# Shifting the shared expert's groups by half a group against the recurrence that hides them

## The edit

The shared expert now has nine groups (`NS`): steps 0 to 3, then seven groups of eight steps that begin at step 4, then steps 60 to 63. The two outer ones are 256 columns wide. The first half group's first layer begins at step 5, as soon as steps 0 to 3 are summed, and its second layer at step 6; its chunks 4 to 7 stand at steps 8 to 11, and from step 12 the next group follows. After step 63, four chunks of the eighth group and eight half-width chunks are left. The first weights are loaded in the order that this needs (`FIRST_PIECES`), and the pieces of the first routed expert are split at steps 12 to 19, before at 8 to 15. TensorE reads the bounds of the routed groups among the last chunks (`BOUNDS_AT`); the product that lists the batches stands at chunk 5 of the rest, before at 4; the output of the last group but one is added behind the first gather, before ahead of it. GpSimd's sums for the gate are put off to fit, and VectorE's write of a new state waits for the sum of one step earlier (`x1_sum`, `s - 1` in place of `s`).

```diff
-POS_AT, LIST_AT = 2, 4
+NS = NG + 1
+POS_AT, LIST_AT = 2, 5
+FIRST_PIECES = [0, 2, 4, 1, 3, 5, 6, 7]
+BOUNDS_AT = {9: (0, 1), 10: (2, 3), 11: (4,)}
+        def steps_of(q):
+            if isinstance(q, int) and q in (0, NS - 1):
+                return slice(0, QT) if q == 0 else slice(T - QT, T)
+            return bass.ds(q * GT - QT, GT)
+        def width(q):
+            return (QT if isinstance(q, int) and q in (0, NS - 1) else GT) * B
+        def chunk_at(g, i):
+            return (g - 1, i + QT) if i < QT else (g, i - QT)
+        def first_chunks(i):
+            return {QT + 1: [0, 1], QT + 2: [2], QT + 3: [3]}.get(i, [])
...
 # ScalarE, after piece_high(i) of steps 0 to 7; VectorE has the like with split_lo
+                for j in first_chunks(i):
+                    gelu_chunk(0, j, E, width(0), j < 2)
-            for i in range(GT):
-                tanh(GT + i, i, i // QT)
-                gelu_chunk(0, i, E, 512, i < 2)
-                piece_high(NP + i)
+            for s in range(GT, 2 * GT + QT):
+                i = s % GT
+                q, j = chunk_at(s // GT, i)
+                tanh(s, i, i // QT)
+                gelu_chunk(q, j, E, width(q))
+                if s >= GT + QT:
+                    piece_high(s - QT)
...
 # VectorE, cell
-                    dve.wait_ge(x1_sum, s)
+                    dve.wait_ge(x1_sum, s - 1)
...
 # VectorE, the gate
-            shared_out(NG - 2, yp)
             dve.wait_ge(list_mm, 1)
...
             gather_first()
+            shared_out(NS - 2, yp)
...
 # TensorE
-            def steps(g, filler, carry, last_group=False):
+            def steps(g, last_group=False):
+                head = g if isinstance(g, int) and g < 2 else None
...
-                    f = g - 1
-                    if filler and i:
-                        layer1(f, i, w_of(0), group_src(f), 512, not carry and i < 2)
+                    q, j = chunk_at(g, i)
+                    if head == 0:
+                        if i == QT + 1:
+                            pe.wait_ge(x1_done, QT)
+                            pe.wait_ge(piece_done, 2)
+                        for j in first_chunks(i):
+                            layer1(0, j, w_of(0), group_src(0), width(0), j < 2)
+                    elif j:
+                        if head == 1 and i == 0:
+                            pe.wait_ge(piece_done, 6)
+                        layer1(q, j, w_of(0), group_src(q), width(q))
...
-                    if filler:
-                        if i == 0:
-                            pe.wait_ge(x1_done, g * GT)
-                            layer1(f, i, w_of(0), group_src(f), 512, not carry)
...
+                    if head != 0 and j == 0:
+                        pe.wait_ge(x1_done, g * GT + QT)
+                        layer1(q, j, w_of(0), group_src(q), width(q))
...
+                    if i < QT + 2:
+                        layer2(g - 1, i + 2, w_of(0), y0, width(g - 1))
+                    else:
+                        if i == QT + 2 and head != 0:
+                            pe.wait_ge(y_read, g)
+                        layer2(g, i - QT - 2, w_of(0), y0, width(g))
...
-            f = NG - 1
-            pe.wait_ge(x1_done, T)
-            for j in range(NCH):
-                layer1(f, j, w_of(0), group_src(f), 512)
...
+            for c in range(T - QT, NS * NCH):
+                q, j = c // NCH, c - T + QT
+                if q == NS - 1:
+                    pe.wait_ge(x1_done, T)
+                layer1(q, c % NCH, w_of(0), group_src(q), width(q))
+                if j in BOUNDS_AT:
+                    sv += group_bounds(pe, BOUNDS_AT[j])
...
-            sv = group_bounds(pe)
```

More of the change, by code:

```diff
@@ L204, in raw_of, with group_bounds, piece_at @@
             return g_f[:, j % 2, 0:n]
-        def group_bounds(eng):
+        def group_bounds(eng, which=range(E + 1)):
             eng.wait_ge(starts_done, 1)
-            return [eng.value_load(starts[0:1, e:e + 1], min_val=0, max_val=MAXG) for e in range(E + 1)]
+            return [eng.value_load(starts[0:1, e:e + 1], min_val=0, max_val=MAXG) for e in which]
         def y_bank(r):
             return [zy[:, bass.ds(((r + 1) % 2) * K + 2 + k, 1), :].rearrange("p i n -> p (i n)") for k in range(K)]
+        def steps_of(q):
[8 more added lines that the diff above has]
+            return {QT + 1: [0, 1], QT + 2: [2], QT + 3: [3]}.get(i, [])
+        def piece_at(n):
+            c = FIRST_PIECES[n] if n < NP else n % NP
+            return slice(c * PIECE, (c + 1) * PIECE)
         def pieces_at(j):
@@ L316, in _ @@
             pool.wait_ge(s_x2, 16)
-            for i in range(GT):
+            put_off = [[i] for i in range(QT)] + [[GT + i, GT + QT + i] for i in range(QT)] + [[QT + i, 2 * GT + i] for i in range(QT)]
+            nth = 0
+            for i in range(GT + QT):
                 split_x(2 * GT + i, i + 1)
                 add_h(GT + i, i)
-                add_seg(i, 2 * i + 1)
-                add_seg(GT + i, 2 * i + 2)
-            with pool.Fori(2, NG - 1) as g:
+                for s in put_off[i]:
+                    nth += 1
+                    add_seg(s, nth)
+            for i in range(QT, GT):
+                split_x(3 * GT + i, GT + i + 1)
+                add_h(2 * GT + i, i)
+                add_seg(2 * GT + i, 2 * GT + i + 1)
+            with pool.Fori(3, NG - 1) as g:
                 for i in range(GT):
@@ L468, in _ @@
                                 act.wait_ge(piece_done, (q + 2) * NP)
-                            gelu_chunk(r + NG, j, e, n, keep=True)
+                            gelu_chunk(r + NS, j, e, n, keep=True)
         @block.vector
@@ L524, in shared_out @@
                 dve.wait_ge(l2_done, (g + 1) * NCH)
-                dve.wait_ge(x1_done, (g + 1) * GT)
+                dve.wait_ge(x1_done, T if isinstance(g, int) and g == NS - 1 else g * GT + QT)
                 for k in range(K):
-                    a = acc[:, k, bass.ds(g * GT, GT), :].rearrange("p t b -> p (t b)")
-                    last = dve.scalar_tensor_tensor(out=a, in0=y[k], scalar=par[:, S_B2 + E * K + k:S_B2 + E * K + k + 1],
+                    a = acc[:, k, steps_of(g), :].rearrange("p t b -> p (t b)")
+                    last = dve.scalar_tensor_tensor(out=a, in0=y[k][:, 0:width(g)], scalar=par[:, S_B2 + E * K + k:S_B2 + E * K + k + 1],
                                                     in1=a, op0=ALU.add, op1=ALU.add)
@@ L572, in _ @@
             for i in range(GT):
-                cell(i, i, i == 0)
+                cell(i, i, i < 2)
                 piece_low(i)
[L575 to L579, removed]
+                for j in first_chunks(i):
+                    split_lo(0, j, width(0))
+            for s in range(GT, 2 * GT + QT):
+                i = s % GT
+                q, j = chunk_at(s // GT, i)
+                if s == GT + QT + 2:
+                    dve.wait_ge(seg_done, QT + 1)
+                    shared_out(0, yp)
+                cell(s, i)
+                split_lo(q, j, width(q))
+                if s >= GT + QT:
+                    piece_low(s - QT)
+            for i in range(QT, GT):
+                q, j = chunk_at(2, i)
+                if i == QT + 2:
+                    dve.wait_ge(seg_done, 2 * GT + QT + 1)
+                    shared_out(1, yp)
+                cell(2 * GT + i, i)
+                split_lo(q, j, width(q))
+            with dve.Fori(3, NG) as g:
                 for i in range(GT):
-                    if i == 2:
-                        dve.wait_ge(seg_done, g * GT + 1)
-                        shared_out(g - 2, yp)
+                    q, j = chunk_at(g, i)
+                    if i == QT + 2:
+                        dve.wait_ge(seg_done, g * GT - QT + 1)
+                        shared_out(g - 1, yp)
                     cell(g * GT + i, i)
-                    split_lo(g - 1, i, 512)
+                    split_lo(q, j, width(q))
             def gate_means():
@@ L775, in _ @@
             n0 = PER[0] * TOKS[ORDER[1]]
[L776 to L779, removed]
+            dve.wait_ge(glo_done, NS * NCH)
+            split_lo(NS, 0, n0)
+            shared_out(NS - 1, y_last)
+            dve.wait_ge(y_read, NS)
             dve.sem_inc(add_done, WIDE + 1)
-            split_lo(NG, 1, n0)
+            split_lo(NS, 1, n0)
             dve.wait_ge(weight_mm, 1)
@@ L792, in _ @@
                         for j in range(2, NCH):
-                            split_lo(r + NG, j, n, keep)
+                            split_lo(r + NS, j, n, keep)
                             if slots_at(q, PER[q], j - 2):
@@ L808, in _ @@
                     with dve.If(r + 1 < sv[q + 1]):
-                        split_lo(r + NG + 1, 0, n, keep)
+                        split_lo(r + NS + 1, 0, n, keep)
                         weigh(r, q)
-                        split_lo(r + NG + 1, 1, n, keep)
+                        split_lo(r + NS + 1, 1, n, keep)
                     with dve.Else():
```

(39 more changed lines are left out.)

87 lines of the change are left out of this document (40 added, 47 removed).

## The program it belongs to

```python
def step(h, xt):                       # 64 steps, h: [64, 256], weight: [512, 512]
    m = jnp.concatenate([xt, h], axis=-1) @ weight + bias
    g = jax.nn.sigmoid(m[:, :256] + 1.0)
    h_new = g * h + (1.0 - g) * jnp.tanh(m[:, 256:])
    return (h_new, h_new)
x = x + ys                             # the states of all steps: [64 batches, 64 steps, 256]
...
gate_logits = jnp.concatenate([full_agg, hp_agg, wp_agg], axis=-1) @ gate_w + gate_b   # means over the steps
...                                    # scale and shift, softmax, top 2 of 4, normalized: w_be
for e in range(4):                     # 256 -> 1024 -> 256
    y = jax.nn.gelu(x @ ew1[e] + eb1[e], approximate=True) @ ew2[e] + eb2[e]
    out = out + w_be[:, e][:, None, None] * mask[e][None, :, None] * y
shared = jax.nn.gelu(x @ sw1 + sb1, approximate=True) @ sw2 + sb2
return x + out + shared
```

## Baseline

| what | value |
|---|---|
| time, median of 3 runs | 665.14 us (664.55 to 665.2) |
| the profiled execution: its own time, its span | 663.72 us, 661.7 us |
| busy: TensorE, VectorE, ScalarE, GpSimd | 641.8, 410.4, 311.5, 254.1 us |
| granted TensorE clock, mean | 0.997 |
| TensorE busy from 0 to 20 us | 15.35 of 20.00 us |
| TensorE busy from 20 to 50 us, in stretches of 5 us | 4.11, 2.99, 4.11, 3.83, 4.25, 4.06 us |
| VectorE busy in the same stretches | 3.84, 3.98, 3.81, 4.11, 3.93, 4.67 us |
| TensorE busy from 50 to 320 us | 269.74 of 270.00 us |
| TensorE busy from 320 to 330, 330 to 340, 340 to 350 us | 10.00, 9.65, 9.51 us |
| TensorE busy from 350 to 640 us | 290.00 of 290.00 us |
| TensorE busy from 640 us to the end | 14.16 of 22.00 us |

### Its profile

One profiled execution on the slowest core, in us unless ns is written; L12 is line 12 of the kernel. 1 busy time (PEld: TensorE's weight loads), 2 busy tenths in 40 slices (PEclk: granted clock), 3 DMA queues, 4 the chain that ended last, 5 costly groups with the idle time before them and its releaser, 6 DMA issues.

```text
span 661.7 us, 16380 instructions
## 1 busy us (share of the span) xinstructions
PE 641.8 (97%) x5732; PEld 551.6 (83%) x5732; DVE 410.4 (62%) x941; ACT 311.5 (47%) x521; POOL 254.1 (38%) x510
## 2 busy tenths in 40 slices
PE   7789999999999999999999999999999999999995
PEld 4678888888888888888778888888888899999995
DVE  5788865665656666577776644554456785555554
ACT  5444443434443344344546544444446664554460
POOL 1477654454454545333434333123311443311300
PEclk9999999999999999999999999999999999999998
DMA  7521100000000000000002100000001320000006
GB/s 264 200 67 49 51 16 2 0 0 0 0 0 0 0 0 0 0 2 2 0 1 81 48 0 0 0 0 0 0 0 58 93 60 0 0 0 0 0 1 255
DMA packets 7748, 20.71 MB, mean 31 GB/s; under 512 B 800, under 2 KB 1056, under 8 KB 7200
## 3 DMA queue, kind: packets, MB, share of 16 engines
q1 hardware_dynamic: 7424, 19.59, 8.8%
q10 hardware_dynamic: 288, 0.64, 0.3%
HBM read 16.03 MB, written 4.19 MB: 31 GB/s over the span
## 4 chain that ended last, share of the span: by engine, by line
PE 92%; DVE 3%; ACT 1%; DMA 1%; issue 1%; POOL 1%; DVEq 0%; SPq 0%; ACTq 0%
PE zy L825 55%; PE hp L825 37%; DMA acc<-in_x 1%; DVE d_t L511 1%; ACT uc L374 1%; DVE d_t L509 0%; DVE h_b L514 0%; DVE acc L770 0%; DVE y_all L651 0%; DVE y_all L698 0%; POOL x_hl L276 0%; ACT zy L369 0%; DVE w_buf L492 0%; DVE gs L633 0%; DVEq L770 0%
## 5 line engine op out<-in xcount | busy, mean ns | idle before, releaser
L485 DVE TENSOR_TENSOR g_lo<-g_f,g_hi 128x512 fp32r<-128x512 f32 (+1 forms) x168 | 125.2, 745 | 162.7 <-ACT g_hi L393 160.5
L825 PE MATMUL zy<-g_hi,w_buf 128*128 128x512 f32 (+1 forms) x704 | 184.6, 384 | 0.0
L393 ACT ACTIVATE g_hi<-g_f 128x512 fp32r<-128x512 f32 (+1 forms) x176 | 108.4, 616 | 152.2 <-PE zy L825 152.1
L386 ACT ACTIVATE g_f<-hp,first 128x512 f32<-128x512 f32 (+2 forms) x180 | 120.9, 672 | 120.8 <-PE hp L825 115.9
L825 PE MATMUL hp<-shared_buf,w_buf 128*128 (+1 forms) x720 | 173.6, 376 | 0.5 <-issue 0.5
L825 PEld LDWEIGHTS hp<-shared_buf,w_buf 128*128 128x128 f32 x720 | 135.0, 188 | 19.9 <-issue 1.1
L825 PEld LDWEIGHTS zy<-g_hi,w_buf 128*128 128x128 f32 x704 | 129.3, 188 | 19.7
L825 PEld LDWEIGHTS zy<-h_b,y_all 128*128 128x128 bf16 x3072 | 93.7, 98 | 25.3 <-issue 14.8
L825 PE MATMUL zy<-h_b,y_all 128*128 128x64 bf16 x3072 | 102.3, 193 | 8.2 <-DVE h_b L514 7.7
L825 PE MATMUL zy<-g_lo,w_buf 128*128 128x512 f32 (+1 forms) x352 | 106.0, 382 | 0.0
L825 PE MATMUL hp<-x_hl,w_buf 128*128 (+1 forms) x384 | 103.3, 404 | 1.0 <-POOL x_hl L276 1.0
(11 more groups left out here) (126 smaller groups left out, 438.0 us busy)
## 6 DMA issues: line engine op xcount, KB each, us to landing
stage<-in_w_exp SPq DMA_DIRECT2D x40, 256.0 KB, 2.9
out_y<-acc SPq DMA_DIRECT2D x2, 1376.0 KB, 4.7
acc<-in_x SPq DMA_DIRECT2D x1, 2048.0 KB, 8.2
acc<-in_x SPq DMA_DIRECT2D x1, 1536.0 KB, 9.8
out_y<-acc SPq DMA_DIRECT2D x1, 1344.0 KB, 5.8
acc<-in_w SPq DMA_DIRECT2D x1, 512.0 KB, 4.5
acc<-in_x SPq DMA_DIRECT2D x1, 512.0 KB, 6.7
acc<-in_w ACTq DMA_DIRECT2D x1, 512.0 KB, 5.5
```

The costliest lines, as they stand in the source:

```text
L386: act.activation(raw_of(j, n, keep), hp[j % 2][:, 0:n], ACT.Gelu_apprx_tanh, bias=par[:, S_B1 + e * NCH + j:S_B1 + e * NCH + j + 1]).then_ ...
L393: act.activation(chunk_of(j, n, keep)[0], raw_of(j, n, keep), ACT.Copy).then_inc(ghi_done, 1)
L485: dve.tensor_tensor(lo, raw_of(j, n, keep), hi.bitcast(F32), ALU.subtract).then_inc(glo_done, 1)
L825: return pe.matmul(out_, lhsT=lhsT, rhs=rhs, start=start, stop=stop, skip_group_check=True)
```

## Timing with the edit

The edit hardly moved the run time (-0.39%).

The changed kernel took 662.99 us (median of 8 executions, 661.02 to 663.48), the kernel before 665.09 us beside it (median of 8, 664.55 to 666.52). The ratio of the mean times (662.59 to 665.21 us) is 0.9961, with a 95% interval from 0.9947 to 0.9974; by the medians it is 0.9968. The forecast was 660.8 us, with a range up to 663.2.

A forecast was written before the change was run, and what follows sets the result against it. TensorE was taken to set the pace nearly everywhere. A net 3.6 us at the head and 0.7 us at the end made 4.3 us, so 660.8 us, with 659.2 to 663.2 us in eight of ten cases.

The forecast's parts named there:

- Net gain at the head: Recurrence after step 5: filling TensorE's idle gaps, less two new idle places, was to gain about 3.6 us.
- 4.9 us of gaps: TensorE idle time after step 5: gaps of 3.7 us plus the pipeline running empty, some 4.9 us that can go.
- a wait of 0.9 us for the sum of the fourth step: New TensorE wait ahead of the input product: GpSimd ends the sum at 31.61 us, step 5's matmuls near 30.7.
- 0.4 us behind step 8: New TensorE idle place: step 8 gets only half-width filler, so the recurrence leaves about 0.4 us there.
- the recurrence's 3.4 us a step: Length of one recurrence step, 3.4 us, used to size the idle time at step 8.
- 0.2 us more for each gap: TensorE gaps after step 5: each also lets the pipeline run empty, put at about 0.2 us more.
- Half width costs nothing: Shared expert on TensorE: six 256-column matmuls take 0.72 us, six of 512 take 1.47, so halves add no work.
- Gain at the end: Gate chain and before the routed groups: 0.84 us of idle time should mostly close, gaining 0.7 us.
- The strongest way to the other side: Eight half chunks at the end held 2.1 us each by other engines, not 1.4: 5.6 us lost, about 666.5 us.

## Looking back

### Why the prediction was right about the direction and twice too large

The main cause of the gain is the one that was forecast: idle time of TensorE in the first steps of the recurrence was filled with the shared expert's first half group. From step 5 to step 16 the kernel before took 49.93 us and the changed one 48.09. With the half group held back to step 8 and all else kept, that stretch took 49.28 us, and the kernel 662.9 us in the median, its two values 1.6 and 1.2 us above those of the changed kernel. What else differs from the kernel before brings the remaining 0.65 us; it was not divided. It holds a later wait for the sums, GpSimd's sums and the routed weights put off, and a first chunk that no longer waits 0.69 us for the sum of step 7.

The forecast said 4.3 us; the medians moved by 2.1 us (665.09 to 662.99). Point by point:

- **Net gain at the head, forecast 3.6 us: measured 1.84.** This is the step that failed. Against 4.9 us of gaps to be filled the forecast set two new idle places. One is a wait of 0.9 us for the sum of the fourth step; it measured 0.74. The other is 0.4 us behind step 8; it measured 0.28. Both were about right.

  What the forecast put at nothing were the steps behind, because it took the recurrence's 3.4 us a step from steps 5 to 7. There GpSimd adds a state to the input only after all three parts of the state are written. From step 8 it adds as soon as the state itself is written, while VectorE still splits it. VectorE's three splitting operations then take up to 0.54, 0.32 and 0.56 us in place of 0.29, 0.23 and 0.29, and it writes a new state every 3.88 us (steps 9 to 12). TensorE stops a second time at step 9, for 0.32 us, and the state's matmuls stretch from 1.41 to 1.66, 1.65 and 1.80 us at steps 10, 11 and 14. Together that is 0.32 + 0.25 + 0.24 + 0.39 = 1.20 us.

  With GpSimd's sums of three steps put behind the state, steps 6 to 12 took 23.29 us in place of 24.09, so 0.80 us at steps 9 to 11 are shown to come from these sums. The 0.39 us at step 14 were not tested; there VectorE had also split a full-width chunk and a weight piece, 0.94 us each, just before it wrote the state. The kernel before has the same long operations from step 10 on, but behind its full-width filler the matmuls take 1.41 us again from step 11, so the warning stood in the trace that the forecast was made from.
- **0.2 us more for each gap, because the pipeline runs empty: of the right order.** The forecast gave no row for this term. In the trace before, a step's 48 matmuls took 1.57 or 1.58 us to the next work behind a gap and 1.41 us without one, and six input products took 0.95 us until the idle time after them began, where they take 0.72 in the stream. So the term was not too large, and if anything too small. From step 5 to step 16 TensorE's idle time went from 3.69 us in six gaps to 1.34 in three. The sum of all terms does not close to the last tenths.
- **"Half width costs nothing": nearly.** Behind the state's matmuls, six half-width products take 0.80 us and not 0.72 (35.46 to 36.26, and five more like it), 0.5 us in all. At the end a half chunk of both layers takes 1.44 us, a whole one 2.72 (350.05 to 352.77), so eight halves cost 0.6 us more than four whole chunks.
- **Gain at the end, forecast 0.7 us: there, and lost again in most executions.** VectorE gathers the first batches of the routed experts with eight copies in a row. With a wait for GpSimd inside this row in both kernels, the stretch from the last step to the weight product went from 35.76 to 35.04 us, 0.72 less, in spite of the 0.6 us that the halves cost; TensorE's idle time in it fell from 1.05 to 0.32 us. As the kernels stand, the unbroken run of copies meets GpSimd's subtraction that TensorE needs next. In both traces of the changed kernel GpSimd was shut out to the end of the run: 2.83 us for a subtraction of 0.74, and 1.84 us on TensorE. By their times this happened in eight of thirteen executions (662.81 to 663.48 us) and not in five (661.02 to 661.18). With the waits inside the run the upper value was gone: 661.38 us. What decides whether GpSimd is let in is not shown: with GpSimd's earlier sums put off, one trace (660.93 us) has the subtraction at the same point of the run, and it took 0.97 us. The shift made the collision dearer (1.6 us where the kernel before loses 1.1); that a half chunk leaves GpSimd half the time of a whole one would explain it, but was not tested.
- **The kernel before pays for the same collision, which its trace hid.** Its traced executions took 663.72 and 663.62 us, all others 664.55 or more. One wait that lets GpSimd through brought it from 664.71 to 663.64 us. No trace shows a common execution of it, so that they hold the long subtraction rests on this edit alone. It means that the forecast started from a trace 1.1 us better than the time it was subtracted from.
- **The strongest way to the other side, 2.1 us for each half chunk at the end, did not come about.** Undisturbed, the halves follow each other at 1.44 us, as TensorE wants them.

So the balance of the common executions is: 1.86 us at the head and 0.72 at the end gained, some 0.25 us lost between step 16 and the last step (not explained), 1.1 us of collision in the kernel before traded for about 1.6 us in the changed one (663.0 against 661.38 us). That makes 1.8 us; the 2.1 us were measured against 665.09 us, and in the other comparisons the kernel before took 664.7 to 664.9. The executions that escape the collision lie at 661.05 us, beside the 660.8 that was forecast, but partly for a reason the forecast did not have. That the median lies inside the forecast's range, by 0.2 us, is partly luck too: the forecast knew of neither collision, and the one in the kernel before made up for two thirds of the one in the changed kernel.

### What to carry to other kernels

When a gap of a chain is filled, take the chain's length from the stretch that will be filled and not from a neighbouring one: here 3.4 us a step became 3.9 where another engine worked beside the chain. Where VectorE and GpSimd both touch on-chip memory near the critical path, look for an unbroken run of VectorE operations: one wait inside the run was worth 1.1 us in the kernel before, and three were worth 1.6 us in the changed one. And when the times of a kernel fall on two values, find out which of them the trace shows before subtracting anything from it.

### What the runs showed that was not expected

- Behind a run of VectorE operations without a wait, GpSimd can be shut out to the end of the run. In the two traces of the changed kernel a subtraction that began during the third of eight copies (one every 0.39 us) ended only after the eighth, after 2.83 and 2.82 us, and behind eight two-operand operations two subtractions took 5.80 us. It is not always so: in the trace with GpSimd's sums put off the subtraction began at the same point, 0.86 us into the run, and was let in ahead of the fourth copy (0.97 us). What decides is not shown. The other way round VectorE waited for one operation: a copy of 0.46 us took 1.52 beside a subtraction of 1.34. The Trainium skill, "SBUF — State Buffer", section "Who interferes with whom", says that whoever issues first holds the shared ports for the whole instruction and that the other fully blocks. The traces agree that one blocks the other, and four of them show more: the loser waited through a whole run of instructions.
- In the trace with GpSimd's sums put off, TensorE's clock was granted at half (0.50, that is 1.2 of 2.4 GHz) from 30 to 32 us (0.90 in the 2 us before and 0.75 in the 2 us behind), while in both traces of the changed kernel it stayed at 1.00 there. The matmuls of step 5 took 2.40 us in place of 1.73. From 28 to 30 us, ahead of it, TensorE was busy 0.85 of 2.00 us in this trace, and 0.93 and 0.67 us in the two where the clock stayed, so this busy time does not tell them apart, and what set the fall off is not shown. The stretches of 2 us from 28 us on in the trace with the fall: busy time of TensorE's matmuls and weight loads, VectorE, ScalarE and GpSimd, then the clock, the DMA share and GB/s:

```profile
28.00:30.00 2.00, 0.85 (x23) 0.85 (x24) 1.76 (x7) 0.81 (x3) 0.62 (x2) 0.90 0.42 131
30.00:32.00 2.00, 1.93 (x31) 1.77 (x28) 0.88 (x2) 0.41 (x2) 1.61 (x3) 0.50 0.08 22
```
